# Attention and feed-forward layer on 512 tokens: front and back halves as two skewed streams, maxima by diagonal and other blocks

## The chip, the cores and the metric

The kernel runs on all 8 cores of one Trainium2 chip. Each core does the same work on its own sequence of 512 tokens of width 128; no data pass between cores. The metric is the device time of the slowest core, in microseconds (us). A core has TensorE (PE: matrix products and transposes, with PEld its weight loads), VectorE (DVE), ScalarE (ACT: functions by table, copies), GpSimd (POOL, which here touches only the on-chip memory SBUF, not PSUM), and SyncE (SP), which issues transfers. TensorE writes to 8 banks of PSUM of 128 x 512 float32.

## The reference

```python
x = x + 0.5 * ffn(layernorm(x))
x = x + attn(layernorm(x))
x = x + 0.5 * ffn(layernorm(x))

def ffn(x):                                  # 128 -> 512 -> 512 -> 512 -> 128
    h = silu(x @ w1.T * s1) * (x @ w2.T * s2)
    h = gelu(h @ h1.T * t1); h = gelu(h @ h2.T * t2)
    return h @ w3.T * s3

def attn(x):                                 # 16 heads of width 8, 512 tokens
    h = rms_norm(x, norm1_w)
    q, k, v = heads(h @ wq.T), heads(h @ wk.T), heads(h @ wv.T)
    q, k = rope(q), rope(k)
    p = softmax(where(causal, q @ k.T / sqrt(8), -inf))
    y = x + merge(p @ v) @ wo.T
    h2 = rms_norm(y, norm2_w)
    return y + silu(h2 @ w1.T) * (h2 @ w3.T) @ w2.T   # inner feed-forward
```

The same ffn, with weights of -1, 0 and 1, is used first and last. `ffn` weights are the same in both.

## The kernel before, in words

All activations stay on chip. Tokens lie in four tiles of 128 (`NT`); two tiles make a half (`HALVES`, j = 0 front, 1 back, 256 tokens). The feed-forward blocks go through their layers half by half; each layer's 512 features are four chunks (`KC`). Each engine runs a list of instructions written by hand (`block.tensor`, `block.vector`, `block.scalar`, `block.gpsimd`, `block.sync`), in that order; engines wait for each other by semaphores. PSUM banks are handed out by `Ring`s (A first block, M attention's odds and ends, X maxima, C last), in which an instruction that fills a bank waits for the last reader of its former content.

*Feed-forward.* `pe_xT` transposes the normalised input; ScalarE copies its high part (rounded to the format of the fast matmul), VectorE the remainder (`act_xT`, `dve_xT`). The gated part (`pe_gated_by_flag`) multiplies chunk by chunk by w1 and w2; ScalarE takes the silu (L289), VectorE the product (L311), ScalarE its high part (L295), GpSimd or VectorE its remainder (L334). `pe_hidden` (L367) does the two hidden layers with eight matmuls a chunk, ScalarE two gelus a chunk in the first (L376, L378) and one in the second; `pe_out` (L401) projects back, VectorE adds to x (L409). The flags (`dve_low_halves` L633, `act_low_halves`, `pe_flag`) find out at run time whether the weights are exact in the fast format; `act_weights` (L621) and GpSimd copy weights to it.

*Normalisations.* `Norms`: VectorE's statistics, GpSimd's base and power (`pool_factor`, about a microsecond), VectorE's scaling. For the second norm of attention ScalarE makes squares (`act_squares`).

*Attention.* `pe_qkv`, rotation on VectorE (`dve_rope`), copies on ScalarE (`act_qk_hi`) and remainders on GpSimd (`pool_qk_lo`). Four heads are a group (`NG` = 4 groups). `pe_columns` (L770) transposes the queries and keys of a group for all four tiles; ScalarE spreads the keys of each head into their own rows (`act_k`, L782; `dve_k` does two heads of group 0), and copies the queries (`act_q`, L776). For each group `pe_max` (L797) forms query-by-key scores in 11 units, adds the causal mask to the last 128 keys of each head by a matmul with the identity (L799), and VectorE takes negated row maxima (`dve_max`, L806). The maxima go as two more columns into the queries (`dve_max_parts`, `pe_mT`), so that the second pass of scores, key-by-query (`pe_scores`, L837), comes out with the maximum subtracted. A unit is one bank; ten units a group (`UNITS`, `NU`). ScalarE takes exponentials (`act_exp`, L848), GpSimd masks the diagonal blocks (`pool_mask`, L859), and TensorE multiplies with V and a column of ones (`pe_context`, L871). TensorE issues one maximum unit of later groups behind each score unit (`next_max`). Contexts are transposed, divided (`dve_ctxT`), transposed again (`cT`) and projected (`wo`), the last group in two halves, both after its last scores.

*Second norm to the end.* Inner feed-forward (`f2.pe_gated`, L264, with three matmuls for each output), its output, third layer norm, and the last feed-forward.

`pe_keep_clock` (L679) multiplies zeros into a spare bank, 128x512 each, so many times as `KEEP_CLOCK` says for each place.

## Time and profile before

| what | value |
|---|---|
| median of 3 runs | 156.14 us (155.82 to 156.46) |
| profiled execution | 156.47 us, span of its slowest core 154.8 us |
| spans of the 8 cores | 151.9 to 154.8 us |
| TensorE busy | 133.1 us, 86% of the span, 926 matmuls, of which 50 are zeros to keep the clock |
| weight loads | 99.3 us, 64% |
| ScalarE, VectorE, GpSimd busy | 91.4, 80.7, 36.8 us |
| transfers | 4.30 MB read in the first 20 us, 0.26 MB written at the end |

How to read it: a matmul's recorded duration includes its way through the array, so that durations of neighbours overlap; where a rate matters, the distance of starts or the length of a piece with its count is the measure. The share of TensorE is an average over stages: full in the scores and hidden layers, part empty between blocks.

### The profile page before, as it was taken

How to read it: one execution, taken by the hardware profiler on the slowest of the kernel's cores; microseconds unless marked ns; L12 is line 12 of the kernel's file. 1: busy time of each engine (PE TensorE's matmuls, PEld its weight loads, DVE VectorE, ACT ScalarE, POOL GpSimd, SP SyncE). 2: the span in 40 equal slices, each digit the busy share in tenths (PEclk: the TensorE clock that was granted, in tenths of full speed). 3: DMA queues.
4: the chain of work that ended last, by engine and by line, in shares of the span. 5: the costliest groups of instructions: out<-in, count | busy, mean ns of one | idle time of the engine just before them, and what ended most of it. 6: DMA issues, size and time to landing. Idle time of an engine off the chain costs nothing.

```text
span 154.8 us, 3269 instructions; the slowest of 8 cores (151.9 to 154.8 us)
## 1 busy us (share of the span) xinstructions
PE 133.1 (86%) x926; PEld 99.3 (64%) x926; DVE 80.7 (52%) x198; ACT 91.4 (59%) x201; POOL 36.8 (24%) x72
## 2 busy tenths in 40 slices
PE   4849659999987889999999999887599677899993
PEld 1226449999963546566657655444299546799992
DVE  1463857660246849889966941022465467463011
ACT  3313888684256569849866849648253028997420
POOL 5160533000056580001413204140210223300000
PEclk9986975899999999999999999999999999999999
DMA  2999500000000000000000000000000000000001
GB/s 67 293 283 285 189 4 4 0 4 4 0 4 2 0 0 0 0 6 0 2 0 4 0 0 4 0 0 0 0 4 2 0 4 2 4 4 4 4 0 68
DMA packets 2613, 4.85 MB, mean 31 GB/s; under 512 B 672, under 2 KB 1056, under 8 KB 2592
## 3 DMA queue, kind: packets, MB, share of 16 engines
q1 hardware_dynamic: 2304, 4.30, 9.2%
q8 instruction: 14, 0.23, 0.7%
q10 hardware_dynamic: 288, 0.27, 0.6%
q14 instruction: 7, 0.06, 0.1%
HBM read 4.30 MB, written 0.26 MB: 29 GB/s over the span
## 4 chain that ended last, share of the span: by engine, by line
PE 64%; ACT 12%; DVE 8%; issue 7%; POOL 3%; DMA 3%; DVEq 0%; ACTq 0%; POOLq 0%
PE psum L367 22%; PE psum L837 9%; PE psum L401 6%; PE psum L871 6%; PE psum L797 5%; ACT wide L782 5%; PE psum L264 4%; DMA x<-in_x 3%; PE psum L770 2%; PE psum L281 2%; ACT g L289 2%; PE psum L799 2%; POOL ln_factor L171 2%; DVE hf L311 1%; DVE xn L180 1%
## 5 line engine op out<-in xcount | busy, mean ns | idle before, releaser
L367 PE MATMUL psum<-wide,h 128*128 128x256 f32 x256 | 34.2, 298 | 1.7 <-DVE hf L311 1.4
L367 PEld LDWEIGHTS psum<-wide,h 128*128 128x128 f32 x256 | 33.4, 206 | 2.2 <-issue 2.2
L806 DVE TENSOR_REDUCE neg_max<-psum 128x1 f32<-128x384 f32 (+3 forms) x44 | 25.7, 637 | 4.7 <-PE psum L799 4.2
L848 ACT ACTIVATE place<-psum 128x512 f32<-128x512 f32 x40 | 22.4, 617 | 9.6 <-PE psum L837 9.2
L797 PE MATMUL psum<-wide,qT 128*128 128x512 f32 (+1 forms) x44 | 18.0, 426 | 0.7 <-ACT qT L776 0.4
L859 POOL TENSOR_SCALAR_AFFINE_SELECT place<-place 128x512 f32<-128x512 f32 x16 | 10.0, 635 | 35.5 <-ACT place L848 35.5
L837 PE MATMUL psum<-qT,wide 128*128 128x384 f32 (+2 forms) x64 | 17.9, 356 | 0.3
L679 PE MATMUL psum<-zero 128*128 128x512 bf16 x50 | 16.4, 460 | 1.9 <-DVE ones L1094 1.9
L391 ACT ACTIVATE hy<-psum,scales 128x256 f32<-128x256 f32 x16 | 7.6, 475 | 8.8 <-PE psum L367 8.6
L281 PE MATMUL psum<-xT,w 128*128 128x256 f32 x32 | 9.7, 329 | 3.4 <-DVE hf L311 1.5
L837 PEld LDWEIGHTS psum<-qT,wide 128*128 128x128 f32 x64 | 10.3, 192 | 3.2 <-issue 2.8
L168 POOL TENSOR_SCALAR ln_base<-ln_mv 128x2 f32<-128x2 f32 x8 | 1.6, 198 | 41.8 <-DVE ln_mv L154 33.5
L409 DVE TENSOR_TENSOR x<-x,psum 128x256 f32<-128x256 f32 x6 | 2.5, 420 | 16.9 <-PE psum L401 16.9
L799 PE MATMUL psum<-mask,ident 128*128 128x128 bf16 (+2 forms) x44 | 11.2, 254 | 0.0
L334 POOL TENSOR_TENSOR wide<-hf,wide 128x256 fp32r<-128x256 f32 x10 | 7.1, 729 | 14.1 <-ACT wide L295 14.1
L281 PEld LDWEIGHTS psum<-xT,w 128*128 128x128 f32 x32 | 6.4, 200 | 6.1 <-issue 6.0
L679 PEld LDWEIGHTS psum<-zero 128*128 128x128 bf16 x50 | 5.4, 111 | 7.6 <-issue 5.7
L797 PEld LDWEIGHTS psum<-wide,qT 128*128 128x128 f32 x44 | 8.3, 189 | 2.9 <-issue 2.5
L384 DVE TENSOR_TENSOR wide<-g,wide 128x256 fp32r<-128x256 f32 x16 | 6.8, 424 | 6.2 <-ACT g L378 6.2
L311 DVE SCALAR_TENSOR_TENSOR hf<-psum,scales,g 128x256 f32<-128x256 f32 x16 | 7.5, 481 | 4.7 <-PE psum L282 2.4
L289 ACT ACTIVATE g<-psum,scales 128x256 f32<-128x256 f32 x16 | 7.2, 465 | 4.4 <-PE psum L282 4.4
L871 PE MATMUL psum<-place,V 128*16 128x256 f32 (+3 forms) x144 | 9.6, 404 | 0.0
(107 smaller groups left out, 214.8 us busy)
## 6 DMA issues: line engine op xcount, KB each, us to landing
raw_h<-in_ffn_h SPq DMA_DIRECT2D x4, 512.0 KB, 10.0
place<-in_attn_w SPq DMA_DIRECT2D x2, 256.0 KB, 9.3
raw_w<-in_ffn_w ACTq DMA_DIRECT2D x1, 256.0 KB, 5.2
x<-in_x SPq DMA_DIRECT2D x1, 256.0 KB, 4.7
raw_w<-in_ffn_w SPq DMA_DIRECT2D x1, 256.0 KB, 5.5
w<-in_ffn_w SPq DMA_DIRECT2D x1, 256.0 KB, 12.1
wa<-in_attn_qkvo SPq DMA_DIRECT2D x1, 256.0 KB, 11.0
iw<-in_attn_w SPq DMA_DIRECT2D x1, 256.0 KB, 9.7
```

What stands on the lines that cost most here:

```text
L281: pe.matmul(bank, w[:, cols], self.b.xT[:, j, HI], start=True, stop=False)
L289: act.activation(self.b.g[:, self.slot(key)], self.ring.bank(("a", "a", j, c), SH), ACT.Silu, scale=scale[:, c:c + 1]).then_inc(self.ring. ...
L367: last = pe.matmul(bank, w[:, k, cols], self.b.H[:, j, src, k, dp], start=(k == 0 and dp == HI), stop=(k == KC - 1 and dp == LO))
L401: last = pe.matmul(bank[:, i * P:(i + 1) * P], self.b.hy[:, j, k, i * P:(i + 1) * P], w[:, k, :], start=(k == 0 and i == 0), stop=(k == KC ...
L679: pe.matmul(psum[:, bank, :], zeros.to_broadcast([P, P]), zeros.to_broadcast([P, S]), start=True, stop=True)
L797: pe.matmul(heads, qT[:, c, i * P:(i + 1) * P], kz[:, HG * c + r0:HG * c + r0 + n, 0:width], start=True, stop=False)
L799: pe.matmul(heads[:, :, i * P:width], ident16[:, :], mask16[:, :].unsqueeze(1).to_broadcast([P, n, P]), start=False, stop=True).then_inc(X ...
L806: v.tensor_reduce(neg_max[:, c % 2, i, r0:r0 + n], seen, AX_X, ALU.max, negate=True).then_inc(X.read["dve"], 1)
L837: last = pe.matmul(bank[:, col:col + S - j * P if j != 3 else S], kz[:, HG * c + r, j * P:(j + 1) * P], qT[:, c, j * P:S], start=True, sto ...
L848: act.activation(PT[:, c % 2, u], psum[:, score_bank(n), :], ACT.Exp, scale=SCALE).then_inc(exps, 1)
L859: g.affine_select(out=view, in_=view, compare_op=ALU.is_ge, fill=0.0, base=0, pattern=[[0, HG], [1, P]], channel_multiplier=-1).then_inc(m ...
L871: last = pe.matmul(psum[SLOT * r:SLOT * r + NV, bank, first:past], V[:, j, HG * c + r, :], PT[:, c % 2, u, at + first:at + past], start=(j ...
```

## The change

It reorders the work of all engines so that the front half is ahead of the back half; the arithmetic of the result stays the same.

1. *Maxima.* A tile's scores for the maximum are cut into the diagonal block of all four heads (one bank, one mask matmul of 512 columns) and the earlier keys without any mask. There are still 11 units a group with the same columns; mask matmuls fall from 44 to 16. The two part maxima are joined by a minimum of the negated values.
2. *Blocks.* Queries and keys of groups 0 and 1 come together, first for tiles 0 and 1 (block A), then for 2 and 3 (B). Group 0's maxima are returned in two parts (0A, 0B). Groups 2 and 3 stay whole.
3. *Scores in two parts.* For groups 0 and 3 the ten units are three for front queries and seven for back ones; in group 0 the first three are done before the back's maxima, in group 3 they allow the front's context, division, projection, residual and normalisation to start while the back's scores run. `MAX_AFTER` is the list of how many maximum units have been issued after each score unit.
4. *Last blocks.* Inner feed-forward, output and normalisation run front first: the front's output and statistics lie under the back's inner matmuls, and two hidden chunks of the front stand ahead of the back's gated part. `Y_AFTER` is 1 for 2 and is used in the last block too.
5. *Start.* w1's transfer moves from ScalarE's queue to SP's, second; w2's and h1a's copies move from GpSimd to ScalarE, h1b's from ScalarE to GpSimd; the flag of w1 and w2 is read before the second transpose; h1a's reduction stands ahead of the gated part.
6. The normalisation of x into y2 moves from VectorE to GpSimd, ahead of the masks. The zero matmuls after the last context (places cT 0, wo 0, wo, xT ia, xT a: 1+2+3+4+4) are dropped, two are put in (last context), qkv 3 has 4 for 5, max 4 for 6 and 2 at a new place, columns A.

```diff
+def max_units(c, tiles):
+    units = []
+    for i in tiles:
+        units.append((c, i, DIAGONAL, 0, HG))
+        if i:
+            units += [(c, i, EARLIER, r, EARLIER_HEADS[i]) for r in range(0, HG, EARLIER_HEADS[i])]
+    return units
+BLOCKS = {"A": ((0, 1), FRONT), "B": ((0, 1), BACK), "2": ((2,), WHOLE), "3": ((3,), WHOLE)}
+MAX_UNITS = (max_units(0, FRONT) + max_units(1, FRONT) + max_units(0, BACK) + max_units(1, BACK)
+             + max_units(2, WHOLE) + max_units(3, WHOLE))
+UNITS = [split_units(), whole_units(), whole_units(), split_units()]
+MAX_BEFORE_SCORES = 7
+MAX_AFTER = [8, 9, 10] + [17, 18, 20, 21, 22, 23, 25] + [26, 27, 28, 29, 30, 31, 32, 33, 34, 36]
+MAX_AFTER += [37, 38, 39, 40, 41, 42, 43, 44, 44, 44] + [44] * 10
...
         def pe_max(pe, unit):
+            last = pe.matmul(max_view(unit), qT[:, c, i * P:(i + 1) * P], kz_groups[:, c, r:r + n, keys],
+                             start=True, stop=(kind != DIAGONAL))
+            if kind == DIAGONAL:
+                last = pe.matmul(max_view(unit), ident16[:, :], mask16[:, :].unsqueeze(1).to_broadcast([P, n, P]),
+                                 start=False, stop=True)
...
         def dve_max_parts(dve, name):
+            v.tensor_tensor(cols[:, :, :, M_COL], neg_max[:, DIAGONAL, tiles, heads], neg_max[:, EARLIER, tiles, heads],
+                            ALU.min)
+            v.tensor_tensor(row_max[:, tiles, heads], neg_max[:, DIAGONAL, tiles, heads],
+                            neg_max[:, EARLIER, tiles, heads], ALU.min).then_inc(max_hi, 1)
+            v.tensor_tensor(cols[:, :, :, M_COL + 1], row_max[:, tiles, heads], cols[:, :, :, M_COL].bitcast(F32),
...
         @block.sync
+                sp.dma_start(raw["w1"], ffn_w12[0]).then_inc(loaded["w1"], 16)
...
         @block.gpsimd
+                pool_layernorm_factor(pool)
+                pool_layernorm(pool)
+                pool_masks(pool)
...
         @block.scalar
+                act_k(act, "A", [0, 1])
+                act_q(act, "qT", "A")
+                act_k(act, "B", range(HG))
+                act_q(act, "qT", "B")
+                act_q(act, "mT", "0A")
+                for u in range(NA):
+                    act_exp(act, 0, u)
+                act_k(act, "2", range(HG))
+                act_q(act, "qT", "2")
+                act_k(act, "3", [0, 1], False)
+                act_q(act, "mT", "0B")
...
+                act_cT(act, 0)
                 M.wait_read(act, ("wo", 0))
                 ln[2].act_squares(act, 0, y2h[0], fb.t[:, 0])
+                act_table(act, ACT.Silu)
+                act_last_context(act, 1)
                 f2.act_xT(act, "ia", 0, norms[:, 1:2])
+                f2.act_inner(act, 0, 0)
+                act_cT(act, 1)
+                for k in range(1, KC):
+                    f2.act_inner(act, 0, k)
                 M.wait_read(act, ("wo", 1))
                 ln[2].act_squares(act, 1, y2h[1], fb.t[:, 1])
...
         @block.vector
                 f2.dve_out(dve, "iy", 1, xh[1])
                 C.wait_read(dve, ("iy", 1))
                 ln[3].dve_moments(dve, 1, xh[1])
+                for c in range(KC):
+                    f2.dve_gated(dve, 0, c, scales[:, 1])
+                f2.dve_gated_lo(dve, 0, 2)
+                f2.dve_gated_lo(dve, 0, 3)
                 ln[3].dve_normalise(dve, 1, fb.xn[:, 1], xh[1], True).then_inc(f2.xn_ready.sem, 1)
...
         @block.tensor
+                f2.pe_xT(pe, "ia", 0, ident[:, :])
+                pe_last_ctxT(pe, 1)
+                f2.pe_gated(pe, "ia", 0, iw, SPLIT3, range(1))
+                pe_cT(pe, 1)
+                f2.pe_gated(pe, "ia", 0, iw, SPLIT3, range(1, 2))
+                pe_wo(pe, 1)
+                f2.pe_gated(pe, "ia", 0, iw, SPLIT3, range(2, KC))
+                f2.pe_out(pe, "iy", 0, after_inner, iw2)
+                f2.pe_xT(pe, "ia", 1, ident[:, :])
                 f2.pe_gated(pe, "ia", 1, iw, SPLIT3)
                 f2.pe_xT(pe, "a", 0, ident[:, :])
+                f2.pe_out(pe, "iy", 1, after_inner, iw2)
+                f2.pe_gated_by_flag(pe, "a", 0, (w1, w2), (raw_w1, raw_w2), inexact_w)
+                f2.pe_hidden(pe, "h1", 0, "a", h1, raw_h1, 0, inexact_h1, range(2))
                 f2.pe_xT(pe, "a", 1, ident[:, :])
                 f2.pe_gated_by_flag(pe, "a", 1, (w1, w2), (raw_w1, raw_w2), inexact_w)
+                f2.pe_hidden(pe, "h1", 0, "a", h1, raw_h1, 0, inexact_h1, range(2, KC))
+                f2.pe_hidden(pe, "h1", 1, "a", h1, raw_h1, 0, inexact_h1)
```

## Rows read from the trace of the kernel before

**Rows 1.** Spans and granted clocks of the cores.

```profile
core 0: 152.7 us, clock 0.966
...
core 3: 154.8 us, clock 0.965
```

**Rows 2.** Windows of core 3: stretch, length, engines' busy us (instructions), clock, DMA.

```profile
13.40:22.40 9.00, 6.02 (x38) 4.73 (x37) 6.32 (x12) 6.96 (x16) 3.55 (x5) 0.88 0.47 153
...
66.10:99.30 33.20, 32.62 (x240) 20.16 (x240) 21.26 (x43) 23.34 (x43) 8.11 (x13) 1.00 0.01 2
99.30:112.10 12.80, 9.21 (x88) 5.21 (x86) 3.33 (x12) 7.21 (x20) 2.80 (x6) 1.00 0.00 0
...
118.60:126.10 7.50, 5.04 (x40) 4.12 (x38) 3.73 (x15) 0.68 (x2) 1.47 (x4) 1.00 0.00 0
126.10:133.00 6.90, 5.43 (x34) 4.46 (x34) 4.71 (x12) 5.25 (x15) 2.28 (x4) 1.00 0.01 4
```

**Rows 3.** Chain that ended last, first feed-forward: start, length, what.

```profile
1.06 4.68 DMA x<-in_x
...
13.41 0.31 PE psum L281
...
22.34 6.52 PE psum L367 x32
```

**Rows 4.** The same chain, tail of attention to the end.

```profile
105.88 1.28 ACT L673
...
107.72 0.69 ACT squares L160 x4
...
112.15 1.66 PE psum L264 x12
...
126.15 0.36 PE psum L281
...
133.02 15.62 PE psum L367 x128
148.64 3.59 PE psum L401 x32
```

**Rows 5.** Windows of core 0, the same columns.

```profile
122.00:126.00 4.00, 3.22 (x16) 3.11 (x16) 1.81 (x6) 1.46 (x4) 0.88 (x2) 0.57 0.02 6
```

**Rows 6.** Timeline, start of attention: start, length, engine, instruction, count [idle before].

```profile
53.49 0.40 ACT L754 ACTIVATE kx<-qk 128x256 fp32r<-128x256 f32 x1
...
55.45 1.26 ACT L782 ACTIVATE wide<-psum,tables 128x512 fp32r<-128x512 f32 x2 [1.56 <-PE psum L770]
...
57.45 0.47 PE L797 MATMUL psum<-wide,qT 128*128 128x512 f32 x1 [0.35 <-ACT qT L776]
...
68.21 1.13 ACT L848 ACTIVATE place<-psum 128x512 f32<-128x512 f32 x2 [1.30 <-PE psum L837]
```

**Rows 7.** Timeline, last exponentials, and transposes and last subtraction of the last block.

```profile
100.95 1.11 ACT L848 ACTIVATE place<-psum 128x512 f32<-128x512 f32 x2
...
124.08 0.41 PE L238 MATMUL psum<-ident,xn 128*128 128x128 f32 x2 [1.73 <-DVE xn L180]
...
125.12 0.39 DVE L252 TENSOR_TENSOR xT<-psum,xT 128x256 fp32r<-128x256 f32 x1
...
130.87 0.43 DVE L334 TENSOR_TENSOR wide<-hf,wide 128x256 fp32r<-128x256 f32 x1 [0.24 <-ACT wide L295]
```

**Rows 8.** Groups by line: shapes, count, busy us, mean ns, idle before them.

```profile
L806 DVE TENSOR_REDUCE neg_max<-psum 128x1 f32<-128x384 f32 (+3 forms) x44 | 25.7, 637 | 4.7 <-PE psum L799 4.2
...
L633 DVE TENSOR_REDUCE inexact<-raw_h 128x1 f32<-128x1024 uint16 x3 | 3.6, 1207 | 0.0
...
L621 ACT ACTIVATE h<-raw_h 128x1024 fp32r<-128x1024 f32 x1 | 1.0, 1045 | 0.0
```

**Rows 9.** Timeline, two score matmuls a step apart.

```profile
76.81 0.47 PE L837 MATMUL psum<-qT,wide 128*128 128x512 f32 x1
...
77.40 0.47 PE L837 MATMUL psum<-qT,wide 128*128 128x512 f32 x1
```

More of the change, by code:

```diff
@@ L13 @@
 from contextlib import ExitStack
-from itertools import islice
 import concourse.bass as bass
@@ new lines, with mask_steps @@
+UNITS = [split_units(), whole_units(), whole_units(), split_units()]
+NU, NA = len(UNITS[0]), 3
+assert all(len(units) == NU for units in UNITS)
+def mask_steps():
+    split = [(0, 0, 2, 0, SH, 2), (1, 2, 1, 0, P, 3), (2, 7, 2, 0, SH, 9), (3, 9, 1, 0, P, 10)]
+    whole = [(0, 0, 4, 0, S, 4), (1, 4, 4, 0, S, 8), (3, 4, 4, 3 * P, S, 8), (2, 8, 2, 0, SH, 10)]
+    return [(c,) + step for c in range(NG) for step in (split if c in (0, 3) else whole)]
+KEEP_CLOCK = {"start": 12, "xT f": 2, "flag w": 4, "hT 0": 2, "qkv 1": 3, "hT 1": 2, "qkv 3": 4, "columns A": 2,
+              "max": 4, "last context": 2, "xT ia": 3, "iy 0": 2, "iy 1": 2}
@@ L567, in build @@
         max_ring = cycle([2, 3, 4])
-        X = Ring(sem, psum, "max", [((c, u), "dve", next(max_ring)) for c in range(NG) for u in max_units(c)], ())
+        X = Ring(sem, psum, "max", [(unit, "dve", next(max_ring)) for unit in MAX_UNITS])
         C = Ring(sem, psum, "last", last_uses(), (M, X))
@@ L609, in build @@
         max_hi, max_ready = sem("max_hi"), sem("max_ready")
-        scores, exps, masks = sem("scores"), sem("exps"), sem("masks")
+        scores, exps = sem("scores"), sem("exps")
+        masks = Events(sem("masks"), [step[0:2] for step in mask_steps()])
         ctx_done, ctx_read = sem("ctx_done"), sem("ctx_read")
@@ L774, in act_q @@
-        def act_q(act, name, c):
-            M.wait_filled(act, (name, c))
-            act.activation(qT[:, c], M.bank((name, c)), ACT.Copy).then_inc(M.read["act"], 1)
-        def act_k(act, c, heads):
-            M.wait_filled(act, ("kT", c))
-            for r in heads:
-                last = act.activation(kz[:, HG * c + r], M.bank(("kT", c)), ACT.Copy, scale=rows[:, r:r + 1])
-            last.then_inc(M.read["act"], 1)
-        def dve_k(dve, c, heads):
-            M.wait_filled(dve, ("kT again", c))
+                for name in names:
+                    t = kx if name[0].startswith("kT") else qx
+                    groups, tiles, _ = columns_of(name)
+                    bank, at = block_bank(name), (i - tiles[0]) * P
+                    for n, c in enumerate(groups):
+                        done = pe.transpose(bank[:, n, at:at + P], t[:, i, c * P:(c + 1) * P].bitcast(F32), ident[:, :])
+                    if i == tiles[-1]:
+                        done.then_inc(M.filled, 1)
@@ L862, in build @@
-        MASKED_BY = {0: 1, 1: 2, 3: 3, 2: 4}
-        def pe_context(pe, c, j, bank=CTX_BANK, first=0, past=S):
-            first = max(first, j * P)
-            pe.wait_ge(masks, HG * c + MASKED_BY[j])
-            for r in range(HG):
-                u, col = next((u, at) for u, unit in enumerate(UNITS) for head, key, at in unit if (head, key) == (r, j))
-                at = col - j * P
-                last = pe.matmul(psum[SLOT * r:SLOT * r + NV, bank, first:past], V[:, j, HG * c + r, :],
-                                 PT[:, c % 2, u, at + first:at + past], start=(j == KEY_ORDER[0]),
-                                 stop=(j == (KEY_ORDER[-1] if past == S else NTH - 1)))
+                                pattern=[[0, HG], [1, P]], channel_multiplier=-1).then_inc(masks.sem, 1)
@@ new lines, in pe_context @@
+        def pe_context(pe, c, keys, bank=CTX_BANK, cols=(0, S), last_key=KEY_ORDER[-1]):
+            for key in keys:
+                pieces = [(u, piece) for u, unit in enumerate(UNITS[c]) for piece in unit
+                          if piece[1] == key and cols[0] <= piece[2] < cols[1]]
+                for n, (u, (r, _, first, past, at)) in enumerate(pieces):
+                    last = pe.matmul(psum[SLOT * r:SLOT * r + NV, bank, first:past], V[:, key, HG * c + r, :],
+                                     PT[:, c % 2, u, at:at + past - first], start=(key == 0 and n < HG),
+                                     stop=(key == last_key and n >= len(pieces) - HG))
```

504 lines of the change are left out of this document (277 added, 227 removed).

## Prediction, made before the changed kernel ran

> **What bounds the kernel now.** I read the spans of the cores first [rows 1]: core 3 is the slowest at 154.8 us, the others end within 152.7. The profiled execution took 156.47 us, so 1.7 lie around the span; the median of the runs shown is 156.14, 0.3 below it. The sum is made against 156.47 and 0.3 is taken off at the end. A difference of 0.5% (0.8 us) is about what a measurement of this kernel can tell from no change.
>
> The chain that ended last names TensorE for most of the span, so I split the span by stage with the windows [rows 2]. The reader is to see where TensorE is full and where it isn't. While maxima and scores are made (66.1 to 99.3) it is busy 32.62 of 33.20 us. In the gated part of the first feed-forward (13.4 to 22.4) it is busy 6.02 of 9.00. The tail of attention (99.3 to 112.1), the normalisation ahead of the last feed-forward (118.6 to 126.1) and that block's gated part (126.1 to 133.0) are latency: TensorE holds 9.21, 5.04 and 5.43 us, part of it matmuls of zeros that only keep the clock. These are what two skewed streams could fill.
>
> The chain then gives the marks. First gated matmul at 13.41, first hidden-layer matmul at 22.34, and the first 32 of those take 6.52 us [rows 3], 204 ns each, against 15.62 us for 128 in the last feed-forward [rows 4], 122 ns each: core 3 ran them at 1.2 GHz after a stretch with gaps (granted clock 0.88 over 13.4 to 22.4). That is 32 x 82 ns = 2.6 us, nearly what core 3 is longer than the rest. Core 0 instead shows 0.57 at 122 to 126 [rows 5]. The metric is a maximum over cores and pays for whichever loses most.
>
> In the attention ScalarE's last rotation copy ends at 53.89, it starts to spread the keys at 55.45, the first maximum matmul is at 57.45 and the first exponential at 68.21 [rows 6]. The last exponential ends at 102.06 [rows 7]; I call that T. The inner feed-forward starts at 112.15 (T+10.1), the last gated part at 126.15 (T+24.1), the hidden layers at 133.02, and the two outputs end at 152.23 [rows 4].
>
> **The change part by part.**
>
> *First feed-forward, start.* The transfers of x and w1 were in flight together; x took 4.68 us [rows 3]. w1 now follows x on SP's queue, which also puts w2 and the four h pieces one issue later. x may land earlier by what a second 256 KB took from it, at most a fifth of its time (0.9), or not at all; I take 0.4. The flag is read before the second transpose, worth 0 to 0.8: the four clock matmuls still stand ahead of the first gated one; I take 0.7. Together -1.1 (0 to -1.7). w2's and h1a's copies move to ScalarE; if w2 lands late, 0.6 of this returns.
>
> *First feed-forward, gated part.* It took 22.34-13.41 = 8.9 us, in which VectorE made two reductions of 1.21 us and ScalarE one weight copy of 1.05 [rows 8]. One reduction and the copy move ahead of it, where both engines wait for the transposes. The same part without such work takes 133.02-126.15 = 6.87 [rows 4]; with one reduction left, 8.1. I take -1.1 with the gaps around the pieces (0 to -2.0). The block gives -2.2 (0 to -3.7).
>
> *Attention, start.* Block A needs only token tiles 0 and 1, so its columns are transposed while tiles 2 and 3 are still rotated. ScalarE's first key copy then waits only for its own last rotation copy: start 53.95 for 55.45, -1.5. That works because VectorE's four normalisations of x into y2 leave for GpSimd; they stood where VectorE must now spread keys. On GpSimd they stand ahead of all masks, some 3 us; hidden unless the first exponentials' masks are wanted sooner, then up to 1 us. A hidden cost of the same order: ScalarE's rotation copy of tile 0 waits behind the second hT.
> The first exponentials come at about 61, 7 us earlier. I price that at almost nothing. ScalarE still owes ten key copies and two query copies, and the fourth score unit waits for the maxima of group 0's back half, 14 reductions into a row of 0.637 us each [rows 8] with two joins between, from 56.7: near 67.4. That unit comes at about 68.4 with three units done and two key copies owed. What is late next is the same as now. Of the 1.5 I keep 1.0.
>
> *Attention, the maxima.* Columns are equal: before, a group has 5120 for maxima and 2048 of mask; after, 5120 and 4x512. But 11 mask matmuls per group become 4, 28 fewer in all, and the split of groups 0 and 3 adds 16 score and 8 context matmuls. No step of the trace is without a mask, so I bound it. Below: 15 ns each (122 ns for 256 columns against 107 at 2.4 GHz). Above: a step of score, maximum and mask takes 0.59 us [rows 9] against 0.48 for its 1152 columns, and all 110 ns could be the mask's. I take 60: 28x0.06 = 1.7, less 24x0.03 = 0.7 for the added ones, so -1.0 (+0.3 to -2.5). The join of the two part maxima is three small VectorE operations for two, five times for four; VectorE isn't last there. T falls by 2.0 relative to the first block (0 to -3.5).
>
> *Tail of attention and inner block.* After T the front half needs a copy, the output projection and the residual: three times about 0.4 us, as the 0.39 and 0.41 of [rows 7], and handovers, 2.4. Then the chain from squares to the first inner matmul, 107.72 to 112.15 = 4.4 [rows 4], and 0.5 because VectorE first does the back half's division: T+7.3 for T+10.1. The table load (1.28 [rows 4]) no longer stands ahead of the squares. 24 inner matmuls (2.9) with transposes and the back's output projection (1.0): T+11.2. Only then does ScalarE make the back's squares; the same chain with the front's statistics in it on VectorE, 4.8: T+16.0. 24 matmuls 2.9, transposes and the back's output 2.4: the last gated part starts at T+21.3 for T+24.1, -2.8.
>
> *Last feed-forward.* VectorE has the back's residual and statistics ahead of the front's gated part. A half took 131.30-126.15 = 5.15 [rows 7] with the other half's transposes in it; I take 5.4. Then TensorE does two hidden chunks (16x122 ns = 1.95) before the back's transposes, which need 1.5 from transpose to second half of xT, as 124.08 to 125.51 [rows 7]: 8.9. Back gated part 5.15-0.6 and a table load in it, 5.8: 14.7. Then 96 hidden matmuls 11.7 and the outputs 3.6: 30.0 from start to end, where before it is 152.23-126.15 = 26.1. So +3.9: 32 hidden matmuls are done early, but ScalarE idles about 3 us while TensorE keeps the back waiting. With the -2.8 this is +1.1 (-3 to +3).
>
> *Clock matmuls.* 14 of 512 columns leave the tail and the last blocks, two come. The rows that bear on it are core 3's 204 ns and core 0's 0.57. A fall costs at most 2.6; below nothing too, since the denser first block may lose its own 2.6. I take +0.5.
> The Trainium skill, "TensorE: Matmul & The Clock Gate", Part 1, says the throttled state is the default and activity releases it. The rows agree, core 3's hidden layer being slow after gaps; by that rule the new gaps after T would fall, and the sum would be the first rival's.
>
> **Sum.** -2.2-2.0+1.1+0.5 = -2.6: 156.47-2.6 = 153.9, less 0.3 for the median: 153.6.
>
> **Rivals.** *The clock falls in the last third (slower).* Without zero matmuls TensorE has only transposes between about T+2.6 and T+7.3, and waits again for the front's gated part. If one core is at 1.2 GHz at both restarts, each costs up to 2.6 us on the chain, since the back half waits behind the front's matmuls: -2.2-2.0+1.1+5.2 = +2.1, 158.2. It decides once it costs over 3.1 us, so with both falls on one core. For it: the 204 ns. Against: at 133.02 no fall follows a half-filled gated part. Chance 0.20.
> *Nothing on net.* The mask saving is 15 ns each (0.4) and is eaten by the added matmuls, the start of attention is given back, the first block gives 1.5, the last costs 1.1: -0.4, 155.8. For it: 32.62 of 33.20. Chance 0.18.
> *The skew works throughout.* ScalarE and VectorE interleave the halves better than I put it, so the 3 us of idle ScalarE aren't lost (+1.1 becomes -2.5): -2.2-2.0-2.5 = -6.7, 149.5; with the first block's clock loss gone too, 146.9. For it: the latency in 118.6 to 126.1 can vanish. Against: the sums above. Chance 0.22.
> Forecast: 0.40, its own range 152.3 to 155.2.
>
> **Range and chances.** 149.3 to 157.2 leaves about 1 in 10 on either side. Faster 0.66 (forecast, the full skew and a little of the nil case), same 0.14, slower 0.20.
>
> **What would show it.** First hidden matmul near 20.1; first maximum 1.5 us earlier after the first block; first exponential 7 us earlier, the fourth not; T near 98; inner block at T+7.3; last gated part at T+21.3; end of the outputs 30 us after that, with TensorE idle twice between. It is wrong if T is earlier than 96 (mask steps cost more than I think, or another engine was the limit), if the last part takes 27 us or less, or if the clock is low after T.

## The result: 9% slower, and the profile after

The changed kernel takes 170.93 us (median of 4 runs, 170.25 to 171.8) against 156.01 (155.82 to 156.46): ratio 1.093, 95% interval 1.090 to 1.097. The forecast was 153.6 with a range to 157.2, so it missed in size and in direction. In some executions the cores of one die run at a lower clock and end later: medians here are over all executions of a kernel, and ratios leave such executions out.

Spans of the cores after, slowest and fastest of eight:

```profile
core 2: 169.7 us, clock 0.920
...
core 7: 166.1 us, clock 0.928
```

All eight are slower by 13 us or more, and the mean clocks, 0.966 and 0.965 on the cores of [rows 1], are now 0.909 to 0.928. The windows of core 2, with the columns of [rows 2], in this order everywhere: stretch, length, then TensorE, its weight loads, VectorE, ScalarE and GpSimd (busy us and instructions), the granted clock, the share and the GB/s of transfers:

```profile
59.00:73.10 14.10, 10.01 (x57) 7.14 (x56) 9.63 (x22) 10.38 (x19) 1.52 (x3) 1.00 0.01 2
73.10:86.70 13.60, 11.34 (x87) 7.71 (x87) 7.44 (x14) 6.84 (x12) 3.15 (x5) 0.87 0.01 1
86.70:100.60 13.90, 11.62 (x73) 7.66 (x72) 8.29 (x17) 6.84 (x12) 2.51 (x4) 0.87 0.00 0
100.60:111.40 10.80, 10.43 (x102) 7.51 (x102) 1.44 (x6) 7.84 (x15) 2.54 (x4) 0.85 0.01 2
111.40:118.50 7.10, 3.22 (x35) 1.50 (x28) 2.16 (x7) 3.31 (x9) 1.55 (x3) 0.93 0.00 0
118.50:134.60 16.10, 13.63 (x89) 13.14 (x90) 7.08 (x21) 4.89 (x15) 1.95 (x4) 0.82 0.01 2
```

Scores and maxima, where TensorE was busy 32.62 of 33.20 us at clock 1.00, now show it busy 10.01 of 14.10, 11.34 of 13.60 and 11.62 of 13.90, and from 73 on at clocks of 0.85 to 0.87. These are means of stretches that lie partly at 1.2 GHz and partly at 2.4. The clock is a separate loss: less work fits even in a busy microsecond.

The chain that ended last, at its marks (start, length, what). They answer to [rows 3, 4]:

```profile
19.23 6.79 PE psum L367 x32
...
52.94 0.47 PE psum L879
...
118.53 1.62 PE psum L264 x6
...
140.59 3.13 PE psum L367 x16
...
165.12 1.80 PE psum L401 x16
```

| stage | before | after | difference | forecast |
|---|---|---|---|---|
| to the first hidden matmul | 22.3 | 19.2 | -3.1 | -2.2 |
| from there to T (end of the last exponential) | 79.7 | 92.1 | **+12.4** | -2.0 |
| T to the last gated part | 24.1 | 23.3 | -0.8 | -2.8 |
| from there to the end of the outputs | 26.1 | 32.3 | **+6.2** | +3.9 |

With 0.2 more after the outputs this is the whole difference of the spans, 14.9 us. The forecast had +0.5 for the clock on top. The table is of the two slowest cores, and core 3 of before also started late: its first maximum is at 57.5, those of the other seven at 54.2 to 55.0 (after: 50.8 to 53.1). The medians of the eight cores go from 20.7 to 19.4 for the first hidden matmul (-1.3, not -3.1), and from 44.6 to 57.0 for the time from the first maximum to T (+12.3).

Where attention's 12.4 us begin is seen in TensorE's waits there (what it waited for; us in all, times, longest):

```profile
PE psum L836 <- DVE qx L905: 6.2, 3, 2.3
PE psum L836 <- ACT wide L851: 1.4, 1, 1.4
PE psum L879 <- ACT qT L843: 1.4, 1, 1.4
```

L836 transposes the joined maxima (`pe_mT`), L905 is the last operation of the join on VectorE. One of the three stops in the timeline:

```profile
83.90 0.55 DVE L890 TENSOR_REDUCE neg_max<-psum 128x1 f32<-128x384 f32 x1
...
84.39 1.24 POOL L949 TENSOR_SCALAR_AFFINE_SELECT place<-place 128x512 f32<-128x512 f32 x2 [4.06 <-ACT place L941]
84.55 0.52 DVE L900 TENSOR_TENSOR qx<-neg_max 128x16 fp32r<-128x16 f32 x1
84.98 0.16 DVE L902 TENSOR_TENSOR row_max<-neg_max 128x16 f32<-128x16 f32 x1
85.24 0.43 DVE L905 TENSOR_TENSOR qx<-row_max,qx 128x16 fp32r<-128x16 f32 x1
...
86.04 0.68 PE L836 MATMUL psum<-ident,qx 128*128 128x128 f32 x4 [2.26 <-DVE qx L905]
```

TensorE has issued the group's last maximum and at once asks for its join, and stands 2.26 us while VectorE reduces and joins. `MAX_AFTER` says why: for group 1 the count of 22 (its last maximum) is reached in the unit just ahead of `pe_mT`, for groups 2 and 3 likewise. The old order put three score units between. All eight cores show the three stops, of 1.7, 2.3 and 2.3 us. On core 2 the granted clock is 1.00 before the first stop and 0.87 in the stretch after it.

### The profile page after: what moved, and what is told of

Its sections match the earlier page's. It is cut to its first block, busy times and chain, and to the rows that moved or that the text cites. A ratio compares the mean times of both kernels' runs of the same rounds, so it can differ in the third digit from the quotient of the medians.

```text
span 169.7 us, 3267 instructions; the slowest of 8 cores (166.1 to 169.7 us)
## 1 busy us (share of the span) xinstructions
PE 134.3 (79%) x915; PEld 105.8 (62%) x917; DVE 80.7 (48%) x201; ACT 92.6 (55%) x203; POOL 38.9 (23%) x74
## 4 chain that ended last, share of the span: by engine, by line
PE 56%; ACT 14%; DVE 12%; issue 9%; DMA 3%; POOL 2%; DVEq 1%; SPq 0%; ACTq 0%; POOLq 0%
PE psum L367 20%; PE psum L928 7%; PE psum L958 5%; PE psum L264 5%; PE psum L879 4%; PE psum L401 4%; ACT wide L851 4%; DMA raw_w<-in_ffn_w 3%; PE psum L836 3%; ACT g L289 2%; PE psum L882 2%; DVE neg_max L890 2%; DVE hf L311 1%; PE psum L992 1%; ACT L716 1%
## 5 line engine op out<-in xcount | busy, mean ns | idle before, releaser
L367 PE MATMUL psum<-wide,h 128*128 128x256 f32 x256 | 35.9, 304 | 6.0 <-DVE wide L334 4.7
L890 DVE TENSOR_REDUCE neg_max<-psum 128x4 f32<-128x512 f32 (+2 forms) x44 | 25.9, 637 | 17.2 <-PE psum L882 11.8
L941 ACT ACTIVATE place<-psum 128x512 f32<-128x512 f32 x40 | 22.9, 598 | 14.3 <-PE psum L928 13.4
L928 PE MATMUL psum<-qT,wide 128*128 128x256 f32 (+3 forms) x80 | 20.8, 361 | 1.0 <-ACT qT L843 0.6
L879 PE MATMUL psum<-wide,qT 128*128 128x512 f32 (+1 forms) x44 | 19.6, 463 | 1.4 <-ACT qT L843 1.4
L949 POOL TENSOR_SCALAR_AFFINE_SELECT place<-place 128x512 f32<-128x512 f32 x16 | 10.1, 638 | 42.8 <-ACT place L941 42.6
L928 PEld LDWEIGHTS psum<-qT,wide 128*128 128x128 f32 x80 | 14.6, 225 | 4.8 <-issue 4.1
L722 PE MATMUL psum<-zero 128*128 128x512 bf16 x35 | 10.5, 429 | 2.1 <-DVE ones L1207 2.0
L836 PE MATMUL psum<-ident,qx 128*128 128x128 f32 x32 | 5.6, 284 | 7.0 <-DVE qx L905 6.2
L264 PE MATMUL psum<-xT,iw 128*128 128x256 f32 x48 | 8.9, 350 | 2.7 <-DVE xT L254 2.7
L264 PEld LDWEIGHTS psum<-xT,iw 128*128 128x128 f32 x48 | 8.1, 251 | 3.1 <-issue 3.1
L851 ACT ACTIVATE wide<-psum,tables 128x512 fp32r<-128x512 f32 x14 | 8.7, 685 | 2.4 <-PE psum L836 2.4
## 6 DMA issues: line engine op xcount, KB each, us to landing
place<-in_attn_w SPq DMA_DIRECT2D x2, 256.0 KB, 11.1
iw<-in_attn_w SPq DMA_DIRECT2D x1, 256.0 KB, 12.3
```

What stands on the lines that cost most here:

```text
L264: last = pe.matmul(bank, w[:, wp, c * P:(c + 1) * P], self.b.xT[:, j, dp], start=(n == 0), stop=(n == len(parts) - 1))
L367: last = pe.matmul(bank, w[:, k, cols], self.b.H[:, j, src, k, dp], start=(k == 0 and dp == HI), stop=(k == KC - 1 and dp == LO))
L722: pe.matmul(psum[:, bank, :], zeros.to_broadcast([P, P]), zeros.to_broadcast([P, S]), start=True, stop=True)
L836: done = pe.transpose(bank[:, n, at:at + P], t[:, i, c * P:(c + 1) * P].bitcast(F32), ident[:, :])
L851: last = act.activation(kz_groups[:, groups[0]:groups[-1] + 1, r, cols], block_bank(("kT", block)), ACT.Copy, scale=rows[:, r:r + 1])
L879: last = pe.matmul(max_view(unit), qT[:, c, i * P:(i + 1) * P], kz_groups[:, c, r:r + n, keys], start=True, stop=(kind != DIAGONAL))
```

## The experiments

Marks of each slowest core, in us; "inner", "gated" and "outputs" are the start of the inner feed-forward, of the last gated part (both from T) and of the last output matmul (from the gated part). Ratios are to the old kernel on the same chip. The slowest cores differ in when they start, so two columns give medians of the eight cores: "attention" is first maximum to T, "tail" is T to the start of the last output matmul.

| kernel | first max | T | inner | gated | outputs | attention | tail | median | ratio (95%) |
|---|---|---|---|---|---|---|---|---|---|
| before | 57.5 | 102.1 | +10.1 | +24.1 | +25.8 | 44.6 | 49.9 | 156.01 | 1 |
| after | 52.9 | 111.4 | +7.2 | +23.3 | +32.0 | 57.0 | 55.5 | 170.93 | 1.093 (1.090 to 1.097) |
| a_pace | 52.8 | 102.7 | +7.6 | +24.5 | +34.5 | 49.9 | 56.5 | 166.07 | 1.058 (1.051 to 1.064) |
| b_late | 56.9 | 112.8 | +10.1 | +24.1 | +26.6 | 55.5 | 50.7 | 167.98 | 1.071 (1.062 to 1.079) |
| b_diag | 57.4 | 101.9 | +10.1 | +24.0 | +25.6 | 44.5 | 49.7 | 156.26 | 0.999 (0.996 to 1.001) |
| a_tailclock | 53.0 | 111.5 | +7.2 | +20.9 | +30.9 | 56.7 | 51.9 | 167.62 | 1.077 (1.067 to 1.086) |
| a_pace_clock | 53.7 | 103.6 | +7.3 | +21.0 | +31.0 | 49.9 | 51.8 | 159.85 | 1.024 (1.020 to 1.029) |
| a_order | 51.0 | 100.9 | +7.3 | +21.5 | +31.9 | 49.9 | 50.5 | 158.26 | 1.013 (1.010 to 1.016) |
| a_all | 53.3 | 103.0 | +7.2 | +21.0 | +29.2 | 49.6 | 49.4 | 156.97 | 1.003 (1.000 to 1.006) |
| b_start | 54.4 | 99.1 | +10.1 | +24.1 | +26.7 | 44.6 | 50.3 | 154.32 | 0.987 (0.984 to 0.990) |
| b_start_clock | 55.2 | 99.8 | +10.1 | +24.1 | +25.8 | 44.6 | 49.9 | 154.07 | 0.984 (0.980 to 0.987) |
| a_mtclock | 52.6 | 107.2 | +7.4 | +24.4 | +33.5 | 54.1 | 57.8 | 169.50 | 1.082 (1.079 to 1.084) |
| a_nofront | 54.5 | 105.1 | +7.3 | +21.2 | +28.3 | 50.2 | 49.9 | 158.02 | 157.17 to 159.09, no interval |
| a_max0 | 54.2 | 106.3 | +7.3 | +21.2 | +29.2 | 51.8 | 49.7 | 161.20 | 1.031 (1.027 to 1.035) |
| a_nofront_max0 | 53.1 | 106.3 | +7.3 | +21.2 | +28.4 | 51.8 | 49.6 | 160.89 | 1.028 (1.020 to 1.036) |

**When the last maxima are issued.** In the changed kernel, each group's last ones earlier:

```diff
-MAX_AFTER = [8, 9, 10] + [17, 18, 20, 21, 22, 23, 25] + [26, 27, 28, 29, 30, 31, 32, 33, 34, 36]
-MAX_AFTER += [37, 38, 39, 40, 41, 42, 43, 44, 44, 44] + [44] * 10
+MAX_AFTER = [8, 9, 10] + [17, 19, 20, 22, 23, 24, 28] + [29, 30, 31, 32, 33, 34, 35, 36, 37, 39]
+MAX_AFTER += [40, 41, 42, 43, 44, 44, 44, 44, 44, 44] + [44] * 10
```

> The changed kernel with its maximum units issued at the pace of the kernel before: 28 units issued by the end of group 0's scores and 39 by the end of group 1's instead of 25 and 36, so that groups 2 and 3 have their last maxima 3 score units before TensorE stops for them instead of right before. Theory 1 (TensorE stands 2.3 us at each of mT 2 and mT 3 because the last three reductions and the join lie after its last maximum matmul, and the clock falls behind it): both stops vanish or shrink below 0.5, attention loses its stretches at half clock behind them, 6 to 9 us faster than the changed kernel, about 163. Theory 2 (VectorE is the limit and has no time for it): the stop only moves to the maxima's banks, within 1 us of the changed kernel, 170.

And the reverse alone in the old kernel, its maxima at the changed kernel's late places:

```diff
+PACE = [17, 18, 18, 19, 20, 21, 21, 22, 23, 25] + [26, 27, 28, 29, 30, 31, 32, 33, 34, 36]
+PACE += [37, 38, 39, 40, 41, 42, 43, 44, 44, 44] + [44] * 10
...
-                        next_max(2 if u == NU - 1 else 1)
+                        next_max(PACE[NU * c + u] - PACE[NU * c + u - 1] if NU * c + u else PACE[0] - 17)
```

> The kernel before with the maximum units of groups 1 to 3 issued at the pace of the changed kernel (22 by the seventh score unit of group 0, 33 and 44 likewise), nothing else. Theory 1 (that pace makes TensorE stop at each mT, and with it the clock): three stops of 1.5 to 2.3 us and half-clock stretches, 6 to 10 us slower than before, 162 to 166. Theory 2 (the changed kernel's loss in attention comes from its blocks and its splits, not from the pace): within 2 us of before.

TensorE's waits in b_late, then in a_pace:

```profile
PE psum L773 <- DVE qx L817: 6.2, 3, 2.1
```

```profile
PE psum L836 <- DVE qx L905: 0.6, 1, 0.6
```

In the old kernel the pace alone makes attention 10.9 us longer and the time 11.6 us (7%), more than the forecast of 6 to 10; mended in the changed kernel it brings attention from 57.0 to 49.9 and T of the slowest core from 111.4 to 102.7. The cause of most of the miss is shown from both sides. The gain of a_pace in time is only 4.9 us, for a forecast of 6 to 9, because the last third of the slowest core then ran at a low clock to its end; its windows:

```profile
110.30:127.30 17.00, 14.53 (x91) 14.19 (x91) 7.17 (x21) 4.88 (x15) 1.95 (x4) 0.74 0.01 2
127.30:150.00 22.70, 17.06 (x107) 16.08 (x107) 10.60 (x27) 13.96 (x35) 3.77 (x6) 0.72 0.01 2
```

**Stop or clock?** The changed kernel with eight zero matmuls (1.7 us) in each stop, which stays as long:

```diff
+            if name in "123":
+                M.pe_take(pe, ("mT", name))
+                pe_zeros(pe, 8, 0)
             pe_columns(pe, [("mT", name)])
```

> The changed kernel as it is, with eight zero matmuls of 512 columns (1.7 us) in a spare bank ahead of each of the three waits for a group's joined maxima, where TensorE stood 1.7 to 2.3 us. The stops stay as long as they are, only the clock can change. Theory: of the 8.7 us that issuing the last maxima earlier gave, 6.2 are the stops themselves and 2.5 the clock that fell behind them: T near 109 for 111.4, granted clock 0.97 or more over 73 to 111, time 168.5. Rival: the clock is most of it: T near 106, time 165.5. Second rival: the zeros push the return of the maxima back and gain nothing: T 111 or later, 171.

```profile
73.10:86.70 13.60, 13.09 (x107) 8.70 (x105) 7.75 (x15) 8.10 (x15) 3.15 (x5) 1.00 0.01 1
```

T came to 107.2, between the two forecasts, with clock 1.00 from 73.1 to T. The slowest core of after is one of two that lost clock behind all three stops, so the split is better read from the medians of attention: 57.0 after, 54.1 with the zeros, 49.9 in a_pace. Of 7.1 us, 2.9 were the clock and 4.2 the stops themselves (forecast 2.5 and 6.2). In time little was left (169.5), as the clock then fell in the last third (outputs +33.5).

**Zeros in the last third, and both mends together.** `pe_zeros` again: 6 after the last context, 5 after the back's context transposes, 8 around the inner back half, 8+4+4 in the last feed-forward.

> The changed kernel with zero matmuls put back from the last context to the end (6 after the last context, 5 ahead of the inner block, 4 and 4 around the back's transposes, 8 ahead of the first hidden layer, 4 ahead of the back's gated part, 4 ahead of the back's first hidden layer), in banks that TensorE already holds. Theory 1 (the clock falls there because the zeros were taken out): inner block to end back to my hand-made 21.3 - 7.3 + 30.0 = 44 us from 48.4, so about 4 us faster, 167. Theory 2 (the skewed order itself costs it, the clock hardly): within 1.5 us, 169.5 to 171.

> Both earlier edits on the changed kernel: maximum units at the old pace and zero matmuls in the last third. Theory 1 (two separate causes that add: 8.7 us of attention from the stops at mT, 3 to 7 us of clock in the last third, where the paced kernel alone had lost even more clock): last exponential near 102.7, last gated part 21 us after it, end 31 after that, about 157 to 159. Theory 2 (the zeros only move the fall elsewhere): 163 or more.

```profile
118.60:132.30 13.70, 12.93 (x97) 11.35 (x99) 7.05 (x21) 4.87 (x15) 1.95 (x4) 1.00 0.01 2
138.10:149.00 10.90, 9.17 (x62) 7.64 (x65) 3.79 (x9) 6.41 (x16) 1.43 (x2) 1.00 0.01 3
```

These are the windows of a_tailclock. The last gated part comes at T+20.9 for 23.3, near the forecast 21.3, and the outputs 1.1 us sooner after it; the clock is 1.00 in both windows (0.82 and 0.85 in the same stages of after, 118.5 to 134.6 and 140.6 to 151.7). Together the mends give 11.1 us and come to 159.85, just above the forecast of 157 to 159; 3.6 over before remain.

**The masks.** The diagonal and earlier units in the old kernel, with 28 mask matmuls fewer and the join of the two part maxima added:

```diff
-            pe.matmul(heads[:, :, i * P:width], ident16[:, :], mask16[:, :].unsqueeze(1).to_broadcast([P, n, P]),
-                      start=False, stop=True).then_inc(X.filled, 1)
+            if not kind:
+                last = pe.matmul(heads, ident16[:, :], mask16[:, :].unsqueeze(1).to_broadcast([P, n, P]),
+                                 start=False, stop=True)
```

> The kernel before with the maxima alone cut into diagonal and earlier blocks (16 mask matmuls for 44, same units, same pace, join of the two maxima added). Theory 1 (TensorE's instructions limit the scores): 1 to 2 us faster, 154.5. Theory 2 (two score banks passed between TensorE and ScalarE, 0.64 us a unit, are the limit, whatever else TensorE does): within 0.5 us of before. Theory 3 (the longer join on VectorE makes TensorE wait for mT): 1 to 2 us slower.

The stretch from first maximum to T, before and then b_diag:

```profile
57.50:102.00 44.50, 42.58 (x296) 26.60 (x300) 28.65 (x58) 33.55 (x62) 9.34 (x15) 1.00 0.01 1
```

```profile
57.40:101.90 44.50, 42.06 (x272) 26.13 (x276) 28.55 (x62) 33.77 (x62) 9.37 (x15) 1.00 0.01 1
```

TensorE is busy 0.5 us less, 19 ns for each mask matmul, near the prediction's lower bound of 15. From first maximum to T b_diag takes 44.5 us and before 44.6, on every core. What then paces it? A piece of b_diag (core 2) in which no mask matmul stands between the scores (L847) any more:

```profile
73.12 2.60 ACT L858 ACTIVATE place<-psum 128x512 f32<-128x512 f32 x4 [0.33 <-PE psum L847]
...
73.86 0.47 PE L847 MATMUL psum<-qT,wide 128*128 128x512 f32 x1
74.17 0.34 PE L803 MATMUL psum<-wide,qT 128*128 128x384 f32 x1
74.56 0.47 PE L847 MATMUL psum<-qT,wide 128*128 128x512 f32 x1
```

From the score at 73.86 to the next 0.70 us pass, for 896 columns. At 122 ns for 256 columns (15.62 us for 128 matmuls, [rows 4]) that would be 0.43 us of work, an estimate. ScalarE meanwhile does four exponentials without a gap. The exponentials of b_start, where scores alternate between two banks and, in the last group, pass through four:

```profile
84.39 2.55 ACT L848 ACTIVATE place<-psum 128x512 f32<-128x512 f32 x4 [0.23 <-PE psum L837]
...
90.97 4.06 ACT L848 ACTIVATE place<-psum 128x512 f32<-128x512 f32 x8
```

0.64 us for each with two banks, 0.51 with four. In the kernel's order TensorE fills one of two banks only after ScalarE has read it, so time saved on TensorE inside a step becomes waiting for that bank. That TensorE's work isn't the limit is shown by b_diag. That the two banks are is only argued: in the last group no maximum units stand between the scores either, and no run gave the earlier groups four banks.

**The last feed-forward in its old order** (back's transposes and gated part ahead of all hidden layers, that block's zeros dropped), and on top of it group 3's key columns and copies behind the return of group 0's back maxima:

```diff
-                f2.pe_hidden(pe, "h1", 0, "a", h1, raw_h1, 0, inexact_h1, range(2))
                 f2.pe_xT(pe, "a", 1, ident[:, :])
                 f2.pe_gated_by_flag(pe, "a", 1, (w1, w2), (raw_w1, raw_w2), inexact_w)
-                f2.pe_hidden(pe, "h1", 0, "a", h1, raw_h1, 0, inexact_h1, range(2, KC))
+                f2.pe_hidden(pe, "h1", 0, "a", h1, raw_h1, 0, inexact_h1)
```

> The paced kernel with zeros, and in the last feed-forward alone the old order: back's gated part ahead of all hidden layers, its transposes behind the front's gated part. Theory 1 (my step: two hidden chunks ahead of the back's gated part cost 3.9 us, because ScalarE idles while TensorE keeps the back waiting): from first gated matmul of that block to the last output 26 to 27 us instead of 31, so 4 us faster than the paced kernel with zeros, 154. Theory 2 (the loss there was all clock): within 1 us of it.

> As the one before, and group 3's key columns issued behind the return of group 0's back maxima (0B) instead of ahead of it, ScalarE's key copies of group 3 likewise behind the first back exponential. Theory 1 (TensorE stands 1.4 us for bank 1 behind group 2's key copies, VectorE stands with it, and the first back exponential comes late): attention 1 to 2 us shorter than in the one before, about 152.5. Theory 2 (ScalarE's copies are only pushed behind and the next unit waits for them): no change within 0.5 us.

a_order gains 1.6 us for a forecast of 4. From the last gated part to the last output its cores take 28.4 to 31.9 us, where a_pace_clock took 31.0 and the forecast was 26 to 27. With the zeros gone its slowest core 0 ran at 1.2 GHz from 128 to 134 (granted clock 0.50):

```profile
128.00:134.00 6.00, 5.09 (x24) 5.12 (x25) 3.00 (x7) 4.18 (x9) 1.47 (x2) 0.50 0.01 3
```

a_all is 1.3 us faster still and ends level with before. Its edit hardly did that: attention went from 49.9 to 49.6, within the 0.5 us of its second theory. The rest lies in the tail (49.4 for 50.5), which the edit doesn't touch, and why it came is not shown. The hidden layers of the last block start 30.4 to 31.0 us after T on the cores of a_all; before, 31.0 on five cores and 31.8 on three. So the skewed tail is ahead by 3 us at the inner block and at the front's gated part, and at the hidden layers by 0.6 at best. The back half's chain through both normalisations stands ahead of their start, and it is hardly shorter.

**The first block alone**, in the old kernel: w1 second on SP's queue, w2's and h1a's copies on ScalarE, h1b's on GpSimd, the flag ahead of the second transpose, h1a's reduction ahead of the gated part.

> The kernel before with the first block's edits alone: w1 on SP's queue, w2's and h1a's copies on ScalarE, flag ahead of the second transpose, h1a's reduction ahead of the gated part. Theory 1 (they start the hidden layers 2.2 to 3.1 us earlier and nothing gives it back): 2 to 3 us faster than before, 153.5. Theory 2 (the slowest core's clock loss after a gated part takes part of it): 0.5 to 2 us faster.

It gives 2.0 us, the only part that was faster than the old kernel when run by itself. Its slowest core 2 lost clock in the last gated part, behind a gap of 1.73 us, so a second version has seven zeros ahead of the front's last transposes and seven for four behind them:

```diff
+                C.pe_take(pe, ("xT", "a", 0), SH)
+                pe_keep_clock(pe, "iy", 0)
                 f2.pe_xT(pe, "a", 0, ident[:, :])
```

> The old kernel with the new first block, and seven zero matmuls of 512 columns ahead of the front's transposes of the last feed-forward and seven for four behind them. In the run of the first block alone, three of the eight cores showed granted clocks of 0.61 to 0.84 in the window 123.2 to 130.9, behind an idle stretch of TensorE of 1.73 us, and these three ended last. Theory: the fall follows the idle stretch, and zeros in it take 0.5 to 1.5 us off the slowest core: 153.2 us at the median, all cores at 0.95 or more from 118 to 131. Rival: the slowest core merely changes, or the zeros stand ahead of the transposes and delay them: 154.3 or more.

Core 2 in b_start, then in b_start_clock:

```profile
118.60:123.20 4.60, 2.08 (x14) 1.21 (x13) 2.31 (x11) 0.38 (x1) 1.56 (x4) 0.92 0.00 0
123.20:130.90 7.70, 7.28 (x35) 6.82 (x35) 4.80 (x12) 5.41 (x15) 2.21 (x4) 0.61 0.01 3
```

```profile
118.60:123.20 4.60, 4.19 (x24) 2.50 (x23) 3.06 (x12) 1.65 (x5) 0.88 (x2) 1.00 0.02 5
123.20:130.90 7.70, 6.39 (x47) 5.63 (x46) 4.93 (x12) 6.96 (x19) 2.86 (x4) 1.00 0.01 2
```

All eight cores are at 1.00 there, and on core 2 T to the last output falls from 50.8 to 49.9, so the zeros gave 0.9 us back. The rest of the fall of its span, from 152.7 to 149.9, is an earlier start of attention. But core 5 starts late (first maximum at 55.2) and ends at 152.6, and the median is only 154.07, for a forecast of 153.2. The intervals overlap, so the 0.3 us are not shown. It is the best version run.

**Why attention stays 5 us longer** in a_all (first maximum to T 49.6, b_start 44.6). From 52 to 80, a_all and then b_start:

```profile
52.00:80.00 28.00, 22.64 (x129) 15.24 (x133) 21.19 (x45) 19.98 (x37) 10.46 (x15) 1.00 0.00 1
```

```profile
52.00:80.00 28.00, 26.95 (x166) 16.94 (x166) 22.39 (x43) 20.95 (x37) 5.46 (x7) 1.00 0.01 2
```

TensorE is busy 4.3 us less in a_all. The sixteenth exponential, behind which ScalarE pauses for the first context in both, ends at 79.8 against 76.9, although a_all's maxima began 1.1 earlier. So 4.0 of the 5.0 us are lost by then. Counted from the first maximum the fourth exponential starts at 13.4 against 12.9, the twelfth at 23.2 against 19.2, and then nothing more is lost up to the thirty-fifth. The last 1.0 us comes with the last five, where group 3 is split and the front's transposes stand between the back's scores. TensorE's waits from 52 to 80, a_all and then b_start:

```profile
PE psum L843 <- ACT qT L850: 1.9, 2, 1.1
PE psum L886 <- ACT qT L850: 1.4, 1, 1.4
PE psum L935 <- ACT place L948: 1.1, 2, 0.9
PE psum L843 <- ACT wide L858: 0.5, 1, 0.5
PE psum L886 <- DVE neg_max L897: 0.2, 1, 0.2
```

```profile
PE psum L770 <- POOL kx L760: 0.4, 1, 0.4
PE psum L797 <- ACT qT L776: 0.4, 1, 0.4
PE psum L770 <- ACT wide L782: 0.2, 1, 0.2
```

That is 5.1 us against 1.0, and 4.9 of the 5.1 are waits for ScalarE. GpSimd, which has the normalisation of x ahead of its masks, is in none of a_all's rows. Two suspects were tried: the early score units of group 0's front (a_nofront issues them behind both returns of its maxima), and group 1's front maxima standing ahead of group 0's back ones (a_max0, and a_nofront_max0 without early scores):

```diff
-MAX_UNITS = (max_units(0, FRONT) + max_units(1, FRONT) + max_units(0, BACK) + max_units(1, BACK)
+MAX_UNITS = (max_units(0, FRONT) + max_units(0, BACK) + max_units(1, FRONT) + max_units(1, BACK)
```

> The best form of the changed kernel, with the first three score units (front queries of group 0) no longer issued before the maxima of the back half but behind both returns of group 0's maxima. Blocks A and B, the diagonal units and both splits stay. In the stretch 52 to 80 that form keeps TensorE busy 22.6 us of 28, the old kernel with the new first block 27.0, and its TensorE waits for ScalarE's copies 4.4 us there. Theory: the early scores cause it, since TensorE then hands over to ScalarE and back at each step; without them the last exponential comes 1.5 to 3 us earlier (T near 100.5 to 101.5 for 103.0) and the time is 154.5 to 155.5. Rival one: the cost is in the smaller blocks of columns and in group 1's front maxima standing ahead of group 0's back ones, which stay: T 103 to 104. Rival two: the three exponentials done early are a gain that is now lost: T near 105, time 158.5.

> The best form of the changed kernel with the maxima in another order: group 0's back half directly behind its front half, and group 1's front behind them, so that the second return of group 0's maxima waits for 11 reductions and not 14; its first return stands behind three units for six. Theory: these three reductions of 0.64 us each are what holds up the fourth exponential (66.7 in that form, where the old kernel with the new first block has done eight by 70 to its seven): the fourth exponential comes at about 65, T near 101.5 for 103.0, the time 155.5. Rival: ScalarE's key and query copies of group 2, which end at 64.7 there, gate it as well, so at most 0.8 us come back: T 102.2 to 103, time 156.2 to 157. Second rival: TensorE now waits for the query copy of block B ahead of the fourth maximum, and it is slower: T over 103.5.

> The same order of maxima in the form without the early scores, which showed T at 105.1 and its first exponential at 67.4, 12.9 us after its first maximum, against 10.8 in the old kernel with the new first block. Theory: the difference of 2.1 us is group 1's three front maxima ahead of group 0's return (1.9 us): first exponential near 65.5, T 103.2, time 156. Rival: ScalarE's later copies (65.82) gate it: first exponential 66.8 or later, T 104.5 or later, time 157.5.

All three theories fell. Without the early scores T is 105.1, but its slowest core 3 was at 1.2 GHz for a part of 59 to 66 (granted clock 0.76), and three other cores for a part of 60 to 74. The four cores without such a fall take 49.7 us from first maximum to T, a_all 49.6. So the early scores neither cost nor gain, which is the first rival's side. The twelfth exponential starts 23.3 us after the first maximum there (core 1), in a_all 23.2. With the other order the second rival held: in a_max0 TensorE waits for block B's query copy,

```profile
PE psum L843 <- ACT qT L850: 2.1, 1, 2.1
PE psum L886 <- DVE neg_max L897: 1.5, 3, 0.8
PE psum L886 <- ACT qT L850: 1.4, 1, 1.4
```

and the granted clock of core 3 is 0.72 from 60 to 66. Attention takes 51.8 us, and 50.8 on core 2, where the clock held in attention. a_nofront_max0 came out on its rival's side too, with the first exponential at 67.1 and T at 106.3. Core 2 of a_max0, at 0.99 over the run, shows the fourth exponential behind ScalarE's four key copies and two query copies, one of them the return of the maxima:

```profile
61.06 2.42 ACT L858 ACTIVATE wide<-psum,tables 128x512 fp32r<-128x512 f32 x4
63.36 0.61 ACT L850 ACTIVATE qT<-psum 128x512 fp32r<-128x512 f32 x1
64.75 0.38 ACT L850 ACTIVATE qT<-psum 128x256 fp32r<-128x256 f32 x1 [0.77 <-PE psum L843]
66.03 0.60 ACT L948 ACTIVATE place<-psum 128x512 f32<-128x512 f32 x1 [0.90 <-PE psum L935]
```

That is 7.1 us after the first exponential (58.93), in a_all 7.3. The place of the loss is shown: between the fourth and the twelfth exponential, where ScalarE in a_all still copies group 3's keys between the exponentials, while b_start has ended its last key copy at 62.2, ahead of its first exponential. That these copies are what gates it is read from the timeline. a_all had moved them behind the first back exponential: the fourth exponential came 0.8 us earlier than in a_order and T only 0.3. No run took them out of the way, and this stays open.

## Why the prediction was wrong, by its steps

- *First feed-forward:* -3.1 for -2.2 on the slowest cores, inside its bounds, but -1.3 over the medians of eight: part of the 3.1 is luck, core 3 of before having started late. x landed 3.1 us after its issue for 4.7, and 2.6 to 3.6 for 3.4 to 5.0 over the cores (medians 1.1 apart), so the bound of 0.9 for the second transfer was too low. The first 32 hidden matmuls still took 6.79 us.
- *Start of attention:* right for the first maximum, which came 1.6 us earlier on all eight cores, counted from the last output matmul of the first block (13.4 before, 11.9 after; forecast 1.5). Net of the first block the first exponential came 6.3 us earlier for 7. The fourth came 14.1 us after the first maximum, for some 12.5 in the forecast (its 68.4 less 57.45 and the 1.5 saved). "What is late next is the same as now" did not hold: with pace and clock mended (a_all) the twelfth exponential is 4.1 us behind that of b_start, counted from the first maximum. Nothing of the 1.5 was kept.
- *The maxima:* this step failed. It counted columns and instructions and dismissed the join with "VectorE isn't last there", without counting how many score units `MAX_AFTER` leaves between a group's last maximum and its return. In place of -1.0 stood three stops of 6.2 us and the clock behind them; b_late gives 10.9 us of attention for this alone. The mask matmuls took 19 ns each of TensorE's time, not 60, and 0.1 us in all reached T (b_diag). The split attention costs 5.0 us more (a_all against b_start), for which the sum had no term.
- *T to the inner block:* T+7.2 for 7.3, right. *To the last gated part:* T+23.3 for 21.3; with the clock kept 20.9. The order was priced rightly, the clock not.
- *Last feed-forward:* 32.3 for 30.0. With the clock kept the last output matmul starts 1.1 us sooner: about half of the excess is clock, and the two chunks done early at half clock took 3.13 us for 1.95.
- *Clock matmuls:* +0.5 was far too little. a_tailclock gives 3.3 us back (3.6 in the tail's median), where the first rival had 5.2 for two falls, and all cores lost, not one.
- *Rivals:* the first happened on top of a larger loss that no rival named. A rival built from the list of counts against the places of `pe_mT` would have found it.

The Trainium skill, "TensorE: Matmul & The Clock Gate", Part 1, has activity release a throttle that is the default. The runs agree: zeros in the gaps brought 0.82 to 1.00, and their absence lost it.

## What to carry to other kernels

When a hand-written order is changed, count for each wait how much other work lies between the issue of its last producer and the wait itself; keep what the old order had. A saved instruction pays only if its engine paces the step: here TensorE did not. Before a time is read off the slowest core, see whether that core merely started late; the medians of the cores split stop from clock, and showed one apparent gain to be none. And a skew pays only if the half that comes last gets earlier too.

## What the runs showed of the hardware

- In after, the first stop of TensorE (1.7 us) in an otherwise busy stretch was followed by a fall to 1.2 GHz on three of eight cores, the second and third (2.3 us each) on all eight but once (core 4, the second). On core 2 the mean clock was 0.85 to 0.87 over the stretches that follow. By the medians this cost 2.9 us beside 4.2 of stops. Zero matmuls in the stops held 1.00.
- Keeping the clock in one stage did not keep it in the next. a_pace and a_mtclock held 1.00 where after had 0.87 (73.1 to 86.7), and their tails then took 56.5 and 57.8 us in the median for 55.5 of after.
- VectorE's join operations with two SBUF inputs took 0.18 and 0.19 us at 71.5 with GpSimd idle. Beside GpSimd's two masks (84.39 to 85.63) the first and last took 0.52 and 0.43, the last ending 0.04 us after the last mask; the one between them, which started as the second mask did, took 0.16. The Trainium skill, "SBUF — State Buffer", section "SBUF: two separate sides", has such an operation wait for the whole GpSimd instruction if that has started first; the ends of the two slow ones agree.
